# Vision tower on one core: the experts' first layer as plain float32 matmuls of 64 rows, two experts side by side

## The chip, the cores and the metric

The kernel runs on one core of one Trainium2 chip. The metric is the device time of one execution in microseconds (us). Five engines work side by side, each in its own order, and wait for each other through semaphores: TensorE (PE in the profile, its weight loads PEld), VectorE (DVE), ScalarE (ACT), GpSimd (POOL), and SyncE (SP), which issues the DMAs.

## What is computed

128 images of 64 x 64 pixels go through a small Fourier network of four layers and a head, then through attention over 64 tokens of 64 features, and at the end through a mixture of experts. The change touches the mixture alone:

```
xn = (x - mu) * rsqrt(var + EPS) * gamma + beta
logits = xn @ Wr + br
top_vals, top_idx = top_k(logits, 2);  w = softmax(top_vals)
w_full = w placed at its two experts, 0 at the other six
for e in range(8):
    h = gelu(xn @ W1[e] + b1[e])          # 64 -> 128 features
    y += (h @ W2[e] + b2[e]) * w_full[..., e, None]   # 128 -> 64
```

## The kernel before

Fourier layers and head fill the first 4,972 us or so. The stage behind them (`attention_tensor`, `attention_scalar`, `attention_vector`, one function for each engine) makes eight steps of 1,024 tokens, which lie as 8 pairs of blocks on 128 partitions. `run_steps` sets the order: the attention of step 0 alone; then, in a loop, the attention of step `it` with the experts of step `it - 1` woven in by hand; and last the experts of step 7 alone.

The experts of one step are 16 tiles, t = 0 to 15: expert e = t % 8 for one half c = t // 8 of the tokens, 512 columns. A tile has these parts, each of which carries its line:

- up (L355, PE): features times `W1[e]` into the PSUM bank `ps[t % 2]`. Features and weights are held as a float32r high part and a float32r rest, the two halves of the features one above the other on 128 partitions (`feat_hl`), the weights likewise in `w1_hl`, so that two matmuls of 128 rows, summed in the bank, make one product.
- gelu (L459, ACT): `ps[t % 2]` to `hid[t % 2]`.
- bc (L362, PE): the tokens' gate weights of expert e spread over 128 partitions into the one bank `ps[2]`.
- gw (L528, DVE): `hid` times `ps[2]` into `hidw[t % 2]`.
- down (L346, PE; L345 adds the bias ahead of the first expert): `hidw` times `W2[e]`, summed over the experts in `ps[3]`. It is issued one tile late, down(t - 1) behind bc(t).

PE waits ahead of up(t) for gw(t - 2), ahead of bc(t) for gw(t - 1), and ahead of down(t - 1) for gw(t - 1). `experts(it - 1, a, b)` in `attention` puts tiles a to b - 1 between the parts of the attention: 0 to 2 ahead of the transposes of the normed tokens (L388), 3 behind them, then the products q and k (L393, L396), 4, then v and the scores (L402, L410 to L412), 5, the transposes of the softmax (L418), 6, the product with v (L424), 7 and 8, the output product (L430), then 9 to 15, and the transposes of the experts' input (L435). ACT and DVE carry the same tiles in the same places of their own orders.

Behind the transposes of L435, ACT copies the features twice: plain (`feat_t`, L501) for the router (L440) and as the float32r high part (L502). From the high part DVE makes the low part (L605), ahead of the router's logits (L608).

Ahead of step 0 DVE writes the tables: two memsets, `pick_hl` (L638), the high parts of all `W1` into both halves (L640, two casts) and the low parts (L644, two subtractions). PE begins the stage (L331, first matmul L382) when all of it is done and the first tokens are loaded.

The Fourier part holds a matmul of the form that the change brings in: `lift` (L883) multiplies 49 rows at partition 0 and 49 rows at partition 64, plain float32, 128 columns of weights and 512 moving columns, into two PSUM banks.

Of the kernel before, what the change touches and what calls it, by code (L numbers as in the profile page):

```python
# [19 lines left out]
D, E, H = 64, 8, 128  # L20
# [6 lines left out]
def vit_tower(nc, x, p, cst, out, scratch):  # L27
    f32, i32, f32r = mybir.dt.float32, mybir.dt.int32, mybir.dt.float32r
    ALU, ACT, AX = mybir.AluOpType, mybir.ActivationFunctionType, mybir.AxisListType
# [3 lines left out]
    with ctx:  # L33
# [37 lines left out]
        z_hl = sb("z_hl", [128, 2, 2, 1024], f32r)  # L71
# [48 lines left out]
        ps = [ps_y[:, 0, :], ps_y[:, 1, :], ps_t1[:, :], ps_t2[:, :]]  # L120
# [16 lines left out]
        def wait(eng, name, value):  # L137

            if isinstance(value, int) and value <= 0:
                return  # L140
            which = s[name] if isinstance(name, str) else name
            eng.wait_ge(which, value + sum(start for other, start in primed if other is which))
# [79 lines left out]
        def work(n, rows=128):  # L222
            at = free[0]
            free[0] += n
            assert free[0] <= B * MODES, free[0]
            return big[0:rows, at:at + n]
# [4 lines left out]
        def keep(n, rows=128):  # L231
# [4 lines left out]
        TOK = PAIRS * 128  # L236
# [4 lines left out]
        r_w = keep(E, D)  # L241
        e_w1, e_w2 = keep(E * H, D).rearrange("p (e h) -> p e h", e=E), keep(E * D).rearrange("p (e d) -> p e d", e=E)
# [6 lines left out]
        d2, dist, prob, pnorm = (work(512) for _ in range(4))  # L249
        prob_t, att_t = work(TOK, D), qs_t  # L250
        h_res, nrm2, feat = work(512), work(512), work(512)
        feat_t = work(TOK, D)
        logit, expw, mask, wfull = (work(PAIRS * E) for _ in range(4))
        beats, ties = work(512), work(512)
        w_t = work(TOK, E)
# [1 line left out]
        hidw = [work(512) for _ in range(2)]  # L257
        y_t = keep(TOK, D)

        feat_hl = z_hl[:, 0, 0, :]  # L260
        w_hl = z_hl[0:40, 0, 1, :]
        pick_hl = x_hl[0:40, :, :].rearrange("p a (e h) -> p (a e) h", h=128)
        w1_hl = z_hl[:, 1, :, :].rearrange("p a (e h) -> p a e h", e=E)
        o_tok = work(512)
        a_mean, a_var, a_nt, a_rs = (work(PAIRS) for _ in range(4))
        a = {n: sem("a_" + n) for n in (
            "const", "in", "h", "nrm", "nrmt", "nrmtc", "q", "k", "v", "qc", "kc", "vc", "s", "d2", "dist", "dm", "p", "pn", "pt",
            "ptc", "at", "atc", "o", "feat", "featt", "feattc", "logit", "ex", "exc", "w", "wt", "wtc", "up", "bc", "g", "gw",
            "down", "yc", "yt", "out", "stored", "step", "ones", "qb2",
            "split", "fhigh", "flow", "wlow")}  # L270
        primed += [(a["gw"], 2), (a["down"], 2), (a["out"], 1), (a["yt"], 1), (a["yc"], 1)]
        DVE_STEPS = 70
        a_consts = []
# [51 lines left out]
        s_flat, f_flat = (t[:, :, :].rearrange("p a n -> p (a n)") for t in (ps_s, ps_f))  # L325

        def attention_tensor(pe):
            mm = nc.tensor.matmul
            pe.wait_ge(a["const"], a_consts[0])
            pe.wait_ge(a["ones"], 1)  # L330
            pe.wait_ge(a["split"], 3)  # L331

            def turn(dst, src, rows, width):

# [13 lines left out]
            def experts(i, t0, t1):  # L348
                for t in range(t0, t1):
                    c, e = t // E, t % E  # L350
                    if t == 0:
                        pe.wait_ge(a["flow"], i + 1)
                    wait(pe, a["gw"], i * 2 * E + t - 1)
                    for part in range(2):
                        last = mm(ps[t % 2][:, :], w1_hl[:, part, e, :], feat_hl[:, 512 * c:512 * c + 512],  # L355
                                  start=(part == 0), stop=(part == 1))
                    last.then_inc(a["up"], 1)
                    wait(pe, a["gw"], i * 2 * E + t)
                    if t == 0:
                        wait(pe, a["out"], i)  # L360
                        pe.wait_ge(a["wlow"], i + 1)
                    mm(ps[2][:, :], pick_hl[:, e, :], w_hl[:, 512 * c:512 * c + 512], start=True, stop=True).then_inc(a["bc"], 1)  # L362
                    if t:
                        down(i, t - 1)
                    if t == 2 * E - 1:
                        down(i, t)
# [8 lines left out]
            def attention(it, both):  # L375
# [61 lines left out]
                    turn_sum(it - 1)  # L437
                pe.wait_ge(a["feattc"], it + 1)
                for n in range(PAIRS):
                    last = mm(bank_a[:, E * n:E * n + E], feat_t[:, 128 * n:128 * n + 128], r_w, start=True, stop=True)  # L440
                last.then_inc(a["logit"], 1)
                pe.wait_ge(a["flow"], it + 1)
                pe.wait_ge(a["w"], it + 1)
                turn(f_flat, wfull, 128, E).then_inc(a["wt"], 1)

# [3 lines left out]
        def attention_scalar(act):  # L449
# [20 lines left out]
            def attention(it, both):  # L470
# [27 lines left out]
                    experts(it - 1, 7, 2 * E)  # L498
                act.wait_ge(a["featt"], it + 1)
                wait(act, a["down"], 2 * E * it)  # L500
                af(feat_t, f_flat[0:D, :], ACT.Copy).then_inc(a["feattc"], 1)  # L501
                af(feat_hl[0:D, :], f_flat[0:D, :], ACT.Copy).then_inc(a["fhigh"], 1)  # L502
                act.wait_ge(a["ex"], it + 1)
                af(expw, mask, ACT.Exp).then_inc(a["exc"], 1)
                act.wait_ge(a["wt"], it + 1)
# [5 lines left out]
        def attention_vector(dve, newton):  # L511
# [30 lines left out]
            def attention(it, both):  # L542
# [58 lines left out]
                v_.tensor_tensor(groups(feat), groups(feat), row(beta), ALU.add).then_inc(a["feat"], 1)  # L601
                if both:
                    add_sum(it - 1)
                dve.wait_ge(a["fhigh"], it + 1)
                v_.tensor_tensor(feat_hl[D:128, :], f_flat[0:D, :], feat_hl[0:D, :].bitcast(f32), ALU.subtract  # L605
                                 ).then_inc(a["flow"], 1)
                dve.wait_ge(a["logit"], it + 1)
                link(v_.tensor_tensor(groups(logit, E), groups(ps_s[:, 0, 0:PAIRS * E], E), row(r_b), ALU.add))  # L608

# [26 lines left out]
            dve.wait_ge(a["split"], 1)  # L636
            for r in (slice(0, E), slice(32, 32 + E)):
                v_.tensor_copy(pick_hl[r, :, :], pick)  # L638
            for r in (slice(0, D), slice(D, 2 * D)):
                last = v_.tensor_copy(w1_hl[r, 0, :, :], e_w1)  # L640
            last.then_inc(a["split"], 1)
            dve.wait_ge(a["split"], 2)
            for r in (slice(0, D), slice(D, 2 * D)):
                last = v_.tensor_tensor(w1_hl[r, 1, :, :], e_w1, w1_hl[0:D, 0, :, :].bitcast(f32), ALU.subtract)  # L644
            last.then_inc(a["split"], 1)
            run_steps(dve, attention, last_experts)
            add_sum(STEPS - 1)
# [874 lines left out]
```

## Time and profile before

| what | before |
|---|---|
| median of 3 runs | 5721.86 us (5716.95 to 5734.56) |
| the profiled execution's own time | 5729.41 us |
| its span | 5727.7 us |
| PE busy in the span | 5285.1 us (92%) |
| DVE busy | 4230.7 us (74%) |
| ACT busy | 3896.4 us (68%) |
| mean granted TensorE clock | 0.967 |
| TensorE's granted clock in the last seven of 40 slices, in tenths | 9 8 7 7 8 8 8 |

A plain float32 matmul stands in the trace as two weight loads and two matmuls (two passes); a float32r matmul as one of each. In rows of the timeline, neighbours of one line are merged: "x4" is four matmul records, the first number is the start, the second the length up to the end of the last. Ends of matmuls are modelled, so what a matmul costs its engine is read from its start to the start of the next one. The granted clock is 1.00 at TensorE's 2.4 GHz and 0.50 at 1.2 GHz.

### The profile page before, as it was taken

The page shows a single profiled execution, that of the slowest core. Times are in us where ns is not written, and L with a number is a line of the kernel's source. Part 1 is how long each engine was busy: PE and PEld are TensorE (multiplying, and loading weights), DVE is VectorE, ACT ScalarE, POOL GpSimd, SP SyncE. Part 2 cuts the span into 40 slices and gives each one's busy share as a digit, 9 for nine tenths or more (in the row PEclk, how much of TensorE's full clock was granted, in tenths as well). Part 3 has the DMA queues.
Part 4 walks back from the last instruction along what each step waited for, and adds up shares of the span by engine and source line. Part 5 has one row for each costly group of instructions (what it writes and reads, how often), then busy time and mean ns, then how long its engine had stood idle before and what let it go on. Part 6 is the DMA issues. An engine that isn't in the chain of part 4 may idle for free.

```text
span 5727.7 us, 135011 instructions
## 1 busy us (share of the span) xinstructions
PE 5285.1 (92%) x43556; PEld 2997.1 (52%) x43556; DVE 4230.7 (74%) x7712; ACT 3896.4 (68%) x6261; POOL 630.8 (11%) x943
## 2 busy tenths in 40 slices
PE   5887789999999999999999999999999999868778
PEld 2444456666666666666666654433333333334443
DVE  5888899999998999999999975555555555454553
ACT  5898776788666788666888656677777777523333
POOL 0133100233000233000233000000000000000000
PEclk9999999999999999999999999999999999877888
DMA  1334467667676667677676762221111111000000
GB/s 65 124 137 148 137 189 215 217 215 230 200 228 206 217 215 230 201 228 221 211 228 224 210 183 70 75 60 51 46 52 52 52 52 52 13 4 4 7 7 4
DMA packets 397185, 756.31 MB, mean 132 GB/s; under 512 B 245041, under 2 KB 303410, under 8 KB 331322
## 3 DMA queue, kind: packets, MB, share of 16 engines
q1 hardware_dynamic: 377402, 704.04, 38.8%
q0 software_dynamic: 19456, 48.01, 3.7%
q8 instruction: 194, 3.18, 0.2%
q14 instruction: 133, 1.09, 0.1%
HBM read 397.49 MB, written 354.42 MB: 131 GB/s over the span
## 4 chain that ended last, share of the span: by engine, by line
PE 81%; DVE 9%; issue 5%; ACT 3%; SPq 1%; DVEq 0%; ACTq 0%; DMA 0%
PE ps_y L914 18%; PE ps_y L907 9%; PE ps_t L926 9%; PE ps_t L1016 8%; PE ps_t L935 8%; PE ps_f L948 4%; PE ps_f L1001 3%; PE ps_s L893 3%; PE ps_f L986 3%; PE ps_s L961 3%; PE ps_t L1025 2%; PE ps_t L346 2%; PE ps_y L883 2%; ACT big L1169 1%; PE ps_f L336 1%
## 5 line engine op out<-in xcount | busy, mean ns | idle before, releaser
L1146 ACT ACTIVATE big<-ps_y 128x512 f32<-128x512 f32 x1280 | 777.0, 607 | 762.2 <-PE ps_y L914 699.6
L914 PEld LDWEIGHTS ps_y<-conv_now,big 128*128 128x128 f32 x8192 | 993.2, 191 | 520.2 <-issue 520.2
L1309 DVE TENSOR_REDUCE big<-big 128x16 f32<-128x512 f32 x1280 | 841.8, 679 | 522.5 <-ACT big L1146 522.3
L914 PE MATMUL ps_y<-conv_now,big 128*128 128x128 f32 x8192 | 1147.2, 283 | 0.0
L1302 DVE TENSOR_TENSOR big<-big 128x512 f32<-128x512 f32 x1280 | 932.1, 748 | 69.3 <-PE ps_t L926 62.2
L1155 ACT ACTIVATE big<-ps_t 128x512 f32<-128x512 f32 x1024 | 622.4, 608 | 334.2 <-PE ps_t L935 328.5
L926 PE MATMUL ps_t<-ident,big 128*128 128x128 f32 x5120 | 790.5, 277 | 43.9 <-DVE big L1302 42.5
L1162 ACT ACTIVATE big<-ps_t,g_now 128x512 f32<-128x512 f32 x1024 | 809.0, 790 | 9.3 <-PE ps_t L926 8.0
L1150 ACT ACTIVATE big<-ps_y 128x512 f32<-128x512 f32 x1280 | 780.1, 609 | 0.0
L926 PEld LDWEIGHTS ps_t<-ident,big 128*128 128x128 f32 x5120 | 587.6, 142 | 260.9 <-issue 204.8
L935 PE MATMUL ps_t<-ident,big 128*128 128x128 f32 x4096 | 654.4, 283 | 55.9 <-ACT big L1155 55.9
L935 PEld LDWEIGHTS ps_t<-ident,big 128*128 128x128 f32 x4096 | 453.6, 142 | 435.5 <-issue 312.5
L1016 PE MATMUL ps_t<-big,fc_w 128*64 128x512 f32 x2048 | 552.3, 618 | 4.2 <-issue 3.3
L1289 DVE STREAM_TRANSPOSE big<-ps_f 128x1024 f32<-128x1024 f32 x256 | 508.3, 1986 | 27.6 <-issue 26.9
L1174 ACT ACTIVATE big<-ps_t,fc_b 128x512 f32<-128x512 f32 x512 | 355.6, 695 | 115.6 <-PE ps_t L1016 115.6
L948 PE MATMUL ps_f<-big,c_fwh 64*32 64x512 f32 x4096 | 355.8, 599 | 53.1 <-issue 33.7
L829 POOL COPY x_out<-fw_sb 128x312 f32<-128x312 f32 x256 | 107.2, 448 | 2542.8 <-DVE fw_sb L1295 2542.8
L1351 DVE COPY w_raw<-ps_t 128x512 f32<-128x512 f32 x256 | 177.1, 692 | 229.1 <-PE ps_t L926 229.1
L1169 ACT ACTIVATE big<-ps_f,fc_b 128x1024 f32<-128x1024 f32 x256 | 287.4, 1123 | 60.2 <-PE ps_s L1007 59.2
L1001 PE MATMUL ps_f<-w_raw,fc_w 32*128 32x512 f32 x1024 | 289.5, 641 | 4.8 <-issue 4.8
L1007 PE MATMUL ps_s<-w_raw,fc_w 32*128 32x512 f32 x1024 | 289.5, 641 | 0.5 <-DVE fw_sb L1295 0.5
L1169 ACT ACTIVATE big<-ps_s,fc_b 128x1024 f32<-128x1024 f32 x256 | 288.3, 1126 | 0.0
(180 smaller groups left out, 6419.0 us busy)
## 6 DMA issues: line engine op xcount, KB each, us to landing
hstore<-big SPq DMA_DIRECT2D x256, 1024.0 KB, 4.0
big<-hstore SPq DMA_DIRECT2D x256, 1024.0 KB, 5.3
xmodes<-x_out SPq DMA_DIRECT2D x128, 312.0 KB, 4.4
y_kt<-ymodes SPq DMA_DIRECT2D x512, 78.0 KB
ymodes<-y_st SPq DMA_DIRECT2D x192, 144.0 KB, 3.0
mix_room<-xmodes SPq DMA_DIRECT2D x48, 336.0 KB, 7.1
mix_room<-xmodes SPq DMA_DIRECT2D x48, 288.0 KB, 6.2
ymodes<-y_st SPq DMA_DIRECT2D x64, 192.0 KB, 3.4
```

The lines of the kernel that those rows point to most:

```text
L914: last = mm(ps_y[:, wh, 128 * b:128 * b + 128], h_in[k // 2][:, at:at + 128], conv_now[:, :], start=False, stop=(b == 3))
L926: last = nc.tensor.transpose(ps_t1[:, 128 * b:128 * b + 128], xhat[wh][:, 128 * b:128 * b + 128], ident[:, :])
L935: last = nc.tensor.transpose(ps_t2[:, 128 * b:128 * b + 128], h_new[k // 2][:, at:at + 128], ident[:, :])
L948: last = mm(ps_f[at:at + 32, odd, :], c_fwh[r, :], h_px[2 * odd + wh][r, :], start=True, stop=True)
L1016: last = mm(ps_t2[64 * i:64 * i + 64, :], fc2_w[:, :], gelu1[2 * pr + i], start=True, stop=True)
L1146: af(y_sq[wh], ps_y[:, wh, :], ACT.Square).then_inc(s["sq_done"], 1)
L1150: af(y_sb[2 * k + wh], ps_y[:, wh, :], ACT.Copy).then_inc(s["y_read"], 1)
L1155: af(h_px[2 * (k % 2) + wh], ps_t2[:, :], ACT.Copy).then_inc(s["px_done"], 1)
L1162: af(h_new[k // 2][:, at:at + 512], ps_t1[:, :], ACT.Identity if kind == "stem" else ACT.Gelu, bias=g_now[:, 1:2], scale=g_now[:, 0:1]).th ...
L1169: af(h_new[0][:, 1024 * half:1024 * half + 1024], src, ACT.Gelu, bias=fc1_b[:, :]).then_inc(s["g1_done"], 1)
L1302: v_.tensor_tensor(groups(xhat[wh]), groups(y_sb[2 * k + wh]), rstd[:, k // 2, at:at + 16].unsqueeze(2).to_broadcast([128, 16, 32]), ALU.m ...
L1309: v_.tensor_reduce(ss[:, k // 2, at:at + 16], groups(y_sq[wh]), AX.X, ALU.add).then_inc(s["ss_done"], 1)
```

## The change

The high and low parts of features and weights are gone. ACT writes the transposed features as plain float32 twice, to partitions 0 to 63 and to 64 to 127 of `feat_t`. DVE lays the weights out once as `w1_pair`: the even experts on partitions 0 to 63, the odd ones on 64 to 127. At every even t, PE makes up(t) from the upper 64 rows and up(t + 1) from the lower 64, one plain float32 matmul each, into `ps[0]` and `ps[1]`; at an odd t there is no up. Ahead of a pair it now waits for gw(t - 2) and for gelu(t - 1). DVE's step L605 is gone, and PE's waits on it (L352, L442) are now on ACT's second copy.

```
@@ attention_tensor, experts
                 for t in range(t0, t1):
                     c, e = t // E, t % E
                     if t == 0:
-                        pe.wait_ge(a["flow"], i + 1)
-                    wait(pe, a["gw"], i * 2 * E + t - 1)
-                    for part in range(2):
-                        last = mm(ps[t % 2][:, :], w1_hl[:, part, e, :], feat_hl[:, 512 * c:512 * c + 512],
-                                  start=(part == 0), stop=(part == 1))
-                    last.then_inc(a["up"], 1)
+                        pe.wait_ge(a["fcopy"], i + 1)
+                    if t % 2 == 0:
+                        wait(pe, a["gw"], i * 2 * E + t - 1)
+                        wait(pe, a["g"], i * 2 * E + t)
+                        for half in range(2):
+                            r = slice(D * half, D * half + D)
+                            mm(ps[half][:, :], w1_pair[r, e // 2, :], feat_t[r, 512 * c:512 * c + 512], start=True, stop=True
+                               ).then_inc(a["up"], 1)
                     wait(pe, a["gw"], i * 2 * E + t)
@@ attention_scalar
-                af(feat_t, f_flat[0:D, :], ACT.Copy).then_inc(a["feattc"], 1)
-                af(feat_hl[0:D, :], f_flat[0:D, :], ACT.Copy).then_inc(a["fhigh"], 1)
+                af(feat_t[0:D, :], f_flat[0:D, :], ACT.Copy).then_inc(a["feattc"], 1)
+                af(feat_t[D:2 * D, :], f_flat[0:D, :], ACT.Copy).then_inc(a["fcopy"], 1)
@@ attention_vector
-                dve.wait_ge(a["fhigh"], it + 1)
-                v_.tensor_tensor(feat_hl[D:128, :], f_flat[0:D, :], feat_hl[0:D, :].bitcast(f32), ALU.subtract
-                                 ).then_inc(a["flow"], 1)
                 dve.wait_ge(a["logit"], it + 1)
...
-            for r in (slice(0, D), slice(D, 2 * D)):
-                last = v_.tensor_copy(w1_hl[r, 0, :, :], e_w1)
-            last.then_inc(a["split"], 1)
-            dve.wait_ge(a["split"], 2)
-            for r in (slice(0, D), slice(D, 2 * D)):
-                last = v_.tensor_tensor(w1_hl[r, 1, :, :], e_w1, w1_hl[0:D, 0, :, :].bitcast(f32), ALU.subtract)
+            for half in range(2):
+                last = v_.tensor_copy(w1_pair[D * half:D * half + D, :, :],
+                                      e_w1.rearrange("p (e t) h -> p t e h", t=2)[:, half])
             last.then_inc(a["split"], 1)
```

The order of PE in the loop, from tile 1's bc to the products k, before the change (L355 up, L362 bc, L345 and L346 down, L336 transposes, L393 q, L396 k; L142 and L387 are waits against a register):

```order
L362 MATMUL ps_t<-z_hl,x_hl 128x512
L142 REGISTER_ALU
L345 MATMUL ps_t<-big,wslot 64x512
L346 MATMUL ps_t<-big,wslot 64x512
L355 MATMUL ps_y<-z_hl 128x512 x2
L142 REGISTER_ALU
L362 MATMUL ps_t<-z_hl,x_hl 128x512
L346 MATMUL ps_t<-big,wslot 64x512
L387 REGISTER_ALU
L336 MATMUL ps_f<-ident,big 64x128 x8
L355 MATMUL ps_y<-z_hl 128x512 x2
```

And the same place in the changed kernel (its lines: L357 up, L363 bc, L344 and L345 down, L335 transposes):

```order
L363 MATMUL ps_t<-z_hl,x_hl 128x512
L142 REGISTER_ALU
L344 MATMUL ps_t<-big,wslot 64x512
L345 MATMUL ps_t<-big,wslot 64x512
L357 MATMUL ps_y<-big 128x512 x2
L142 REGISTER_ALU
L363 MATMUL ps_t<-z_hl,x_hl 128x512
L345 MATMUL ps_t<-big,wslot 64x512
L388 REGISTER_ALU
L335 MATMUL ps_f<-ident,big 64x128 x8
L142 REGISTER_ALU
```

What moved: up of tile 3 stood behind the transposes and is now ahead of them, beside up of tile 2. "x2" was one product in two float32r matmuls and is now two products of one plain float32 matmul each.

The order of PE from the transposes of the softmax (L336) to the output product (L430), before:

```order
L336 MATMUL ps_s<-ident,big 64x128 x8
L355 MATMUL ps_y<-z_hl 128x512 x2
L142 REGISTER_ALU
L362 MATMUL ps_t<-z_hl,x_hl 128x512
L346 MATMUL ps_t<-big,wslot 64x512
L424 MATMUL ps_f<-big 64x64 x16
L355 MATMUL ps_y<-z_hl 128x512 x2
L142 REGISTER_ALU
L362 MATMUL ps_t<-z_hl,x_hl 128x512
L346 MATMUL ps_t<-big,wslot 64x512
L355 MATMUL ps_y<-z_hl 128x512 x2
L142 REGISTER_ALU
```

And in the changed kernel (L425 is the product with v):

```order
L335 MATMUL ps_s<-ident,big 64x128 x8
L357 MATMUL ps_y<-big 128x512 x2
L142 REGISTER_ALU
L363 MATMUL ps_t<-z_hl,x_hl 128x512
L345 MATMUL ps_t<-big,wslot 64x512
L425 MATMUL ps_f<-big 64x64 x16
L142 REGISTER_ALU
L363 MATMUL ps_t<-z_hl,x_hl 128x512
L345 MATMUL ps_t<-big,wslot 64x512
L357 MATMUL ps_y<-big 128x512 x2
L142 REGISTER_ALU
```

What moved: up of tile 7 now stands with up of tile 6, ahead of the product with v; ahead of tile 8's up stand bc and down only.

## Rows read from the trace of the kernel before

**Rows 1.** Timeline of PE, `lift` at full and at low clock: start us, us, what.

```profile
299.40 1.13 PE L883 MATMUL ps_y<-big 49*128 49x512 f32 x4
300.46 0.66 PE L935 MATMUL ps_t<-ident,big 128*128 128x128 f32 x4
...
305.19 2.08 PE L883 MATMUL ps_y<-big 49*128 49x512 f32 x4
307.20 1.11 PE L935 MATMUL ps_t<-ident,big 128*128 128x128 f32 x4
```

**Rows 2.** Timeline of PE, one tile of the last experts, low clock.

```profile
5691.41 1.22 PE L355 MATMUL ps_y<-z_hl 128*128 128x512 f32 x2
5692.56 0.79 PE L362 MATMUL ps_t<-z_hl,x_hl 40*128 40x512 f32 x1
...
5695.18 1.22 PE L355 MATMUL ps_y<-z_hl 128*128 128x512 f32 x2
```

**Rows 3.** Timeline of all engines, one tile of the last experts, full clock.

```profile
5713.24 0.73 PE L355 MATMUL ps_y<-z_hl 128*128 128x512 f32 x2
5713.90 0.49 PE L362 MATMUL ps_t<-z_hl,x_hl 40*128 40x512 f32 x1
5714.01 0.69 ACT L459 ACTIVATE big<-ps_y,wslot 128x512 f32<-128x512 f32 x1 [1.40 <-PE ps_y L355]
5714.33 1.07 PE L346 MATMUL ps_t<-big,wslot 128*64 128x512 f32 x2
5714.73 0.69 DVE L528 TENSOR_TENSOR big<-big,ps_t 128x512 f32<-128x512 f32 x1 [1.40 <-ACT big L459]
5715.33 0.73 PE L355 MATMUL ps_y<-z_hl 128*128 128x512 f32 x2
```

**Rows 4.** Timelines of PE and ACT in one step; in brackets idle time before, and its releaser.

```profile
5340.15 1.22 PE L355 MATMUL ps_y<-z_hl 128*128 128x512 f32 x2
...
5364.73 1.93 PE L336 MATMUL ps_s<-ident,big 128*64 128x128 f32 x16 [3.25 <-DVE big L587]
...
5370.80 1.02 ACT L496 ACTIVATE big<-ps_f 64x1024 f32<-64x1024 f32 x1 [2.51 <-PE ps_f L424]
5371.72 0.67 ACT L459 ACTIVATE big<-ps_y,wslot 128x512 f32<-128x512 f32 x1
```

**Rows 5.** Timelines of PE and DVE, end of a step: tile 12's bc, low part, logits.

```profile
5301.77 0.50 PE L362 MATMUL ps_t<-z_hl,x_hl 40*128 40x512 f32 x1 [1.77 <-DVE big L528]
...
5317.92 1.90 PE L440 MATMUL ps_s<-wslot,big 64*128 64x8 f32 x16
...
5318.84 1.22 DVE L605 TENSOR_TENSOR z_hl<-ps_f,z_hl 64x1024 fp32r<-64x1024 f32 x1
5320.09 0.22 DVE L608 TENSOR_TENSOR big<-ps_s,wslot 128x64 f32<-128x64 f32 x1
```

**Rows 6.** Timeline ahead of step 0, and its windows (last columns: clock, DMA share, GB/s).

```profile
4977.93 1.39 DVE L640 CAST z_hl<-wslot 64x1024 fp32r<-64x1024 f32 x2
4979.35 2.45 DVE L644 TENSOR_TENSOR z_hl<-wslot,z_hl 64x1024 fp32r<-64x1024 f32 x2
4982.05 1.97 PE L382 MATMUL ps_s<-ident,big 64*64 64x64 f32 x32 [8.51 <-DVE z_hl L644]
...
4979.80:4982.00 2.20, 0.00 (x0) 0.00 (x0) 1.98 (x2) 0.00 (x0) 0.00 (x0) 0.50 0.00 1
```

**Rows 7.** Timeline of DVE, the first copy of steps 2, 3 and 7.

```profile
5150.38 0.69 DVE L571 COPY big<-ps_s 128x512 f32<-128x512 f32 x1
...
5247.02 0.69 DVE L571 COPY big<-ps_s 128x512 f32<-128x512 f32 x1
...
5588.29 0.69 DVE L571 COPY big<-ps_s 128x512 f32<-128x512 f32 x1
```

**Rows 8.** Windows (PE busy follows the length; clock third from the end); PE in step 2.

```profile
5181.88:5212.60 30.72, 29.32 (x89) 15.61 (x89) 8.85 (x15) 7.25 (x10) 0.00 (x0) 0.50 0.00 0
...
5673.40:5700.70 27.30, 26.97 (x36) 7.80 (x36) 5.00 (x8) 5.55 (x9) 0.00 (x0) 0.50 0.00 0
...
5183.28 3.65 PE L336 MATMUL ps_s<-ident,big 128*64 128x128 f32 x16 [3.23 <-DVE big L587]
```

More of the change, by code:

```diff
@@ L251, in vit_tower @@
         h_res, nrm2, feat = work(512), work(512), work(512)
-        feat_t = work(TOK, D)
+        feat_t = work(TOK)
+        w1_pair = work(E // 2 * H).rearrange("p (e h) -> p e h", h=H)
         logit, expw, mask, wfull = (work(PAIRS * E) for _ in range(4))
@@ L258, in vit_tower @@
         y_t = keep(TOK, D)
-        feat_hl = z_hl[:, 0, 0, :]
         w_hl = z_hl[0:40, 0, 1, :]
         pick_hl = x_hl[0:40, :, :].rearrange("p a (e h) -> p (a e) h", h=128)
-        w1_hl = z_hl[:, 1, :, :].rearrange("p a (e h) -> p a e h", e=E)
         o_tok = work(512)
@@ L269, in vit_tower @@
             "down", "yc", "yt", "out", "stored", "step", "ones", "qb2",
-            "split", "fhigh", "flow", "wlow")}
+            "split", "fcopy", "wlow")}
         primed += [(a["gw"], 2), (a["down"], 2), (a["out"], 1), (a["yt"], 1), (a["yc"], 1)]
@@ L330, in attention_tensor @@
             pe.wait_ge(a["ones"], 1)
-            pe.wait_ge(a["split"], 3)
+            pe.wait_ge(a["split"], 2)
             def turn(dst, src, rows, width):
@@ L439, in attention @@
                 for n in range(PAIRS):
-                    last = mm(bank_a[:, E * n:E * n + E], feat_t[:, 128 * n:128 * n + 128], r_w, start=True, stop=True)
+                    last = mm(bank_a[:, E * n:E * n + E], feat_t[0:D, 128 * n:128 * n + 128], r_w, start=True, stop=True)
                 last.then_inc(a["logit"], 1)
-                pe.wait_ge(a["flow"], it + 1)
+                pe.wait_ge(a["fcopy"], it + 1)
                 pe.wait_ge(a["w"], it + 1)
```

## The prediction

> **What bounds the kernel now.** The change touches only the last eighth of the execution: the eight steps of attention and experts, from about 4,978 us to the end. Everything ahead of that keeps its time, so the whole question is what these 750 us do. I read three views of them: the timeline of PE beside those of ACT and DVE through one step and through the last tiles, the windows with the granted clock, and the starts of DVE's first copy of each step, which give the steps' lengths.
>
> They show that no engine bounds the stage throughout. (a) When the experts of step 7 run alone, PE runs without a pause: at low clock a tile takes 5695.18 - 5691.41 = 3.77 us [rows 2], at full clock 2.09 us [rows 3]. (b) Inside the loop PE is the bound from tile 1's bc to the end of the scores, then the softmax on ACT and DVE is (PE stands idle 3.25 us ahead of the transposes of the softmax [rows 4]), then PE again up to the output product, then DVE's two normalisations, during which PE waits for DVE at tile 12's bc for 1.77 us [rows 5]. Only a saving in PE's stretches can move the end. (c) The granted clock is at its lower level for long parts of this stage, whether PE is idle or not: in 27.30 us of the last tiles PE is busy for 26.97 and the clock stays at 0.50 [rows 8].
>
> The sum is made against the profiled execution's own 5729.41 us, of which 5727.7 are the span. That is 7.55 us above the median of the three runs, so the change in time is carried over to the median, 5721.86.
>
> **The change, part by part.**
>
> *The pair.* An up is now 0.66 us of PE at full clock (5713.90 - 5713.24 [rows 3]) and 1.15 at low clock (5692.56 - 5691.41 [rows 2]). The new pair is not in the trace of the experts, but `lift` is the same form: two plain float32 matmuls of up to 64 rows, one over the other in the array, 128 weight columns, 512 moving columns, two PSUM banks. Its four passes take 300.46 - 299.40 = 1.06 us until the next matmul starts, and 307.20 - 305.19 = 2.01 at low clock [rows 1]. So a pair saves 2 x 0.66 - 1.06 = 0.26 us at full clock and 2 x 1.15 - 2.01 = 0.29 at low clock. Over 64 pairs that is 17 to 19 us, if every one lay on the path. Most don't, and the pairing moves work as well.
>
> Between the matmuls of `lift` and the full-height one behind it the trace shows no pause: the next starts 0.07 us ahead of the end of the last [rows 1]. The Trainium skill, "TensorEngine Tiling (Array Packing)", Key Properties, says that changing the tiling mode drains the array, which each pair does twice. By that rule each switch would lose that overlap, and what it makes of the time is the last of the rivals.
>
> *The steps of the loop.* From tile 1's bc to the scores: up(2) becomes the pair (2, 3), up(3) goes, up(4) becomes the pair (4, 5). Up(2) lies in low clock in the steps traced (1.22 long [rows 4]), so this is (2.01 - 1.15) - 0.66 + (1.06 - 0.66) = +0.60 us. Where the clock is already full it is 0.40 - 0.66 + 0.40 = +0.14; and at best, if DVE's normed tokens still come last and hide the first pair, -0.26. Up(5), which leaves the place behind the scores, gains nothing: it stood ahead of the 3.25 us of idle time [rows 4]. From the softmax to the product with v: up(6) becomes the pair (6, 7), +0.40. From that product to the output product: up(7) goes (-0.66), up(8) becomes the pair (8, 9) (+0.40), and the pair now waits for the gelu of tile 7. ACT makes it behind its copy of the product, from 5371.72 to 5372.39; The product's end is at about 5370.7, just ahead of that copy's start [rows 4]; PE would be there 0.43 + 1.00 us later (bc and down [rows 3]), at 5372.1, so it waits about 0.3 us. Together +0.07. In the rest of the step DVE is the bound and nothing changes. Thus the loop loses more by computing odd tiles early, ahead of something that is waited for, than it wins by the pair.
>
> *DVE's low part of the features.* L605 takes 1.22 us, but the router's matmuls end at 5317.92 + 1.90 = 5319.82 anyway, and L608 starts at 5320.09 [rows 5]. Taking L605 away brings L608 forward by 0.2 us at most; PE's wait for it was long over. The ACT copy to the lower partitions takes the place of the copy that is there, and hides behind the router's matmuls as that one does.
>
> So a step changes by +0.60 + 0.40 + 0.07 - 0.2 = +0.87 us, or, at the lower bound, -0.26 + 0.40 + 0.07 - 0.2 = 0.0; seven steps: 0 to +6.1 us. I take +0.3 a step, +2.1 us, because the steps seem to be held at a length: after one of 96.6 us (5247.02 - 5150.38) the next four take (5588.29 - 5247.02) / 4 = 85.3 each [rows 7], and a step whose PE work comes later meets less of a stretch of low clock. Step 0 has no experts; of L605 it gains 0.2.
>
> *The last tiles.* Up(1) falls into a wait. For the other seven pairs the saving is 0.29 at low clock. At full clock PE now gets to the second bc too early: the pair's end (1.13 behind its start [rows 1]), ACT's start (0.04), gelu to gw (5714.73 - 5714.01 = 0.72), gw (0.69) and PE's start (0.05) make 2.63 us, while PE has 1.06 + 0.43 + 1.00 = 2.49 us of work till then [rows 1, 3]. Two tiles take 2.63 + 1.43 = 4.06 instead of 4.18, a saving of 0.12. At 3.6 pairs in the 27.3 us of low clock and 3.4 at full, the saving is 1.0 + 0.4 = 1.4 us, with bounds of 0.8 and 2.0 (all at one level).
>
> *Ahead of step 0.* PE waits for L644 till 4982.05 [rows 6]. Instead of 1.39 + 2.45 us DVE now has two copies of half the size; each takes at most the 0.69 us of a cast, so they end by 4977.93 + 1.39 = 4979.3. Next comes the load of the first tokens, whose packets have landed by 4979.8 [rows 6]. So -2.2 us; if the strided copies were as slow as the subtractions, -1.6.
>
> The sum: -2.2 - 0.2 + 2.1 - 1.4 = -1.7 us, with bounds of -4.4 and +3.4. From 5721.86 that is 5720.2 us. A measurement of this kernel can tell about 0.3%, 17 us, from no change; this is far inside.
>
> **The rivals.**
>
> *The low clock goes away sooner (faster).* A pair keeps the array fed with fewer pauses for weights, so that the stretches at 0.50 in which PE is busy could end sooner. For it: they make up much of the stage's time. Against it: in the 27.3 us of the last tiles the clock stayed low through seven tiles without a pause [rows 8], and the pair is only a quarter of the work. If the 27.3 us become 10, 17.3 / 3.77 = 4.6 tiles win 1.68 us each, 7.7 us; if the one step of 96.6 us comes down to 85.3, that is 11.3 more [rows 7]. With the sum: 5721.86 - 1.7 - 19 = 5701 us.
>
> *The idle time behind the scores grows and the clock falls in it (slower).* In the step of 96.6 us the clock fell at 5181.88, in the 3.23 us of idle time ahead of the transposes of the softmax, and stayed low for 30.72 us [rows 8]; that is where the 11.3 us went. The change takes up(5) out of the work ahead of that idle time, so that 3.25 becomes 3.9 us in every step. It decides from the second step on in which it happens: two cost 22.6 us. With two more such steps: 5743 us. Against it: the four equal steps have nearly the same idle time and kept their clock [rows 4, 7].
>
> *The two halves don't run side by side (slower, and the change doesn't do what it says).* Four passes one after the other at the 0.50 us of a down's pass [rows 3] make 2.0 us, 0.7 more than two ups at full clock. Four pairs a step on the path and seven at the end: 35 x 0.7 = +24 us, 5744 us. `lift` speaks against it.
>
> *The array drains at each change of its division.* 128 switches of 0.07 us [rows 1], all on the path, are +9 us: 5729 us. The Trainium skill's rule on tiling modes, above, is this one; by the row it is not seen.
>
> **How the numbers follow.** The forecast has 0.72, the sooner clock 0.12, the longer idle time 0.10, no overlap 0.03, drains 0.03. The forecast and the drains lie within 0.3%: same 0.75, faster 0.12, slower 0.13. The range: bounds of the sum, 5717 to 5725, widened by what the runs of before differ (5 below and 13 above the median), and then to half of the first two rivals, 5703 to 5737.
>
> **What would show it.** Of the pair: four passes, about 1.06 us from start to next start at full clock, in equal starts two by two. Of the loop: steps of 85 to 87 us, 3.5 to 4 us of idle time ahead of the softmax's transposes, the pair (8, 9) waiting for ACT. Of the start: the first matmul of step 0 at about 4979.9. At the end: 4.06 us for two tiles at full clock, 7.3 at low. The prediction is wrong if pairs take 2 us, or if the time at 0.50 in this stage differs by more than 20 us from before.

## The result, and the profile after

| what | before | changed |
|---|---|---|
| median, on the same chip | 5732.31 us (7 runs, 5716.95 to 5736.59) | 5710.47 us (7 runs, 5707.55 to 5715.56) |
| ratio to before, 95% interval | 1 | 0.9968 (0.9956 to 0.9980) |
| span of the profiled execution | 5727.7 us | 5708.8 us |
| mean granted TensorE clock | 0.967 | 0.965 |

The change makes the kernel 0.32% faster. That is inside the range of 5703 to 5737 us and, just, past the 0.3% that bounded "no change". The forecast of 5720.2 us had given only 1.7 us to the change; against the seven runs of before it is 21.8. The times of before also spread over 20 us, those of the changed kernel over 8. Part of such a spread lies ahead of the stage: in the fourteen profiled executions of all the kernels of this document the head, which no edit touches, ends between 4974.4 and 4986.7 us. So two single executions are better compared by their stages than by their whole times. The three runs at hand for the prediction had a median 10 us below that of the seven.

The windows of the changed kernel, one for each step from DVE's first copy (L572) to the next and the last from there to the end: length, then busy time of PE, PEld, DVE, ACT, POOL, and behind them clock, DMA share and GB/s. They answer to [rows 7].

```profile
4987.72:5067.08 79.36, 40.90 (x300) 31.72 (x300) 31.69 (x81) 16.56 (x17) 0.00 (x0) 0.55 0.02 4
5067.08:5152.44 85.36, 67.11 (x396) 33.81 (x396) 42.55 (x98) 30.42 (x38) 0.00 (x0) 0.82 0.03 7
5152.44:5237.77 85.33, 67.07 (x396) 33.80 (x396) 42.57 (x97) 30.42 (x38) 0.00 (x0) 0.82 0.03 6
...
5493.77:5579.10 85.33, 67.08 (x396) 33.88 (x396) 42.57 (x97) 30.42 (x38) 0.00 (x0) 0.82 0.03 6
5579.10:5708.78 129.68, 102.66 (x460) 43.44 (x460) 54.27 (x114) 41.73 (x56) 0.00 (x0) 0.85 0.02 4
```

Windows of before: the two steps that [rows 7] leave out, the long step, one steady step and the last stretch:

```profile
4984.06:5061.26 77.20, 38.02 (x298) 30.89 (x298) 32.90 (x81) 16.46 (x17) 0.00 (x0) 0.58 0.02 4
5061.26:5150.38 89.12, 72.82 (x396) 37.83 (x396) 43.77 (x98) 30.93 (x38) 0.00 (x0) 0.81 0.03 7
5150.38:5247.02 96.64, 80.57 (x396) 41.63 (x396) 43.79 (x99) 30.93 (x38) 0.00 (x0) 0.74 0.02 5
...
5332.30:5417.63 85.33, 68.14 (x396) 35.43 (x396) 43.80 (x98) 30.70 (x38) 0.00 (x0) 0.88 0.03 6
...
5588.29:5727.72 139.43, 115.99 (x462) 50.02 (x462) 55.48 (x115) 42.92 (x56) 0.00 (x0) 0.82 0.02 4
```

So the 18.9 us between the two spans are: step 0 takes 2.2 us more; the step of 89.1 us is gone (-3.8), and that of 96.6 too (-11.3); the four steps that were steady are 85.3 us in both kernels; the last stretch is 129.7 us instead of 139.4 (-9.7). Ahead of that, step 0 begins 1.65 us sooner behind the end of the head, whose own end happens to lie 5.3 us later in the profiled run (4979.7 instead of 4974.4). No steady step got shorter; the irregular ones and the end did.

The timeline of PE in the changed kernel's last experts (L357 the pair, L363 bc, L345 down), two tiles across the rise of the clock and two at full clock, against [rows 2] and [rows 3]:

```profile
5670.44 2.08 PE L357 MATMUL ps_y<-big 64*128 64x512 f32 x4
5671.53 1.40 PE L363 MATMUL ps_t<-z_hl,x_hl 40*128 40x512 f32 x1
5672.85 1.07 PE L345 MATMUL ps_t<-big,wslot 128*64 128x512 f32 x2
...
5675.44 1.13 PE L357 MATMUL ps_y<-big 64*128 64x512 f32 x4
5676.01 0.79 PE L363 MATMUL ps_t<-z_hl,x_hl 40*128 40x512 f32 x1
5676.73 1.07 PE L345 MATMUL ps_t<-big,wslot 128*64 128x512 f32 x2
5678.07 0.49 PE L363 MATMUL ps_t<-z_hl,x_hl 40*128 40x512 f32 x1 [0.27 <-DVE big L529]
5678.49 1.07 PE L345 MATMUL ps_t<-big,wslot 128*64 128x512 f32 x2
5679.49 1.13 PE L357 MATMUL ps_y<-big 64*128 64x512 f32 x4
```

Four passes have the length of `lift`'s [rows 1]. But bc starts 0.57 us behind the pair, within its second passes: pair and bc together take 5676.73 - 5675.44 = 1.29 us, and at low clock 5672.85 - 5670.44 = 2.41. Two tiles take 5679.49 - 5675.44 = 4.05 us, because PE then waits 0.27 us for the gated hidden layer.

The windows of the last experts, which answer to [rows 8]:

```profile
5665.96:5672.78 6.82, 6.82 (x10) 1.66 (x10) 0.69 (x1) 0.23 (x1) 0.00 (x0) 0.50 0.00 0
5672.78:5706.90 34.12, 29.27 (x86) 9.12 (x85) 10.32 (x15) 9.80 (x16) 0.00 (x0) 1.00 0.01 3
```

Where before stood 27.30 us at 0.50, the changed kernel has 6.82, and full clock to the end of the experts.

In a steady step of the loop (L335 the softmax's transposes, answering to [rows 4]), by the timeline of PE:

```profile
5354.52 3.65 PE L335 MATMUL ps_s<-ident,big 128*64 128x128 f32 x16 [3.90 <-DVE big L588]
...
5364.53 1.13 PE L357 MATMUL ps_y<-big 64*128 64x512 f32 x4 [0.34 <-ACT big L460]
...
5387.62 0.50 PE L363 MATMUL ps_t<-z_hl,x_hl 40*128 40x512 f32 x1 [2.38 <-DVE big L529]
```

The idle time ahead of the softmax's transposes is 3.90 us instead of 3.25, and the pair (8, 9) waits 0.34 us for ACT. The wait of 1.77 us at tile 12's bc [rows 5] is gone there, but tile 15's bc, which also waited 1.77 us before, now waits 2.38 us for DVE: where PE is sooner done, it waits longer.

Ahead of step 0 (all engines, against [rows 6]):

```profile
4983.24 0.85 DVE L638 COPY big<-wslot 64x512 f32<-64x512 f32 x2
...
4985.71 1.98 PE L383 MATMUL ps_s<-ident,big 64*64 64x64 f32 x32 [6.86 <-DMA big<-tok]
```

DVE's two copies take 0.85 us in all, and PE then waits for the load of the first tokens.

### The profile page after: what moved, and what is told of

Its sections match the earlier page's. It is cut to its first block, busy times and chain, and to the rows that moved or that the text cites. A ratio compares the mean times of both kernels' runs of the same rounds, so it can differ in the third digit from the quotient of the medians.

```text
span 5708.8 us, 135064 instructions
## 1 busy us (share of the span) xinstructions
PE 5258.3 (92%) x43556; PEld 2977.8 (52%) x43556; DVE 4218.1 (74%) x7702; ACT 3886.6 (68%) x6261; POOL 630.3 (11%) x943
## 4 chain that ended last, share of the span: by engine, by line
PE 81%; DVE 8%; issue 5%; ACT 3%; SPq 1%; DVEq 0%; DMA 0%; ACTq 0%
PE ps_y L909 18%; PE ps_y L902 9%; PE ps_t L921 9%; PE ps_t L930 8%; PE ps_t L1011 8%; PE ps_f L943 4%; PE ps_f L996 4%; PE ps_s L888 3%; PE ps_f L981 3%; PE ps_s L956 3%; PE ps_t L1020 2%; PE ps_y L878 2%; PE ps_t L345 1%; ACT big L1164 1%; DVE big L1297 1%
## 5 line engine op out<-in xcount | busy, mean ns | idle before, releaser
L1157 ACT ACTIVATE big<-ps_t,g_now 128x512 f32<-128x512 f32 x1024 | 805.4, 787 | 10.4 <-PE ps_t L921 8.9
```

The lines of the kernel that those rows point to most:

```text
L1157: af(h_new[k // 2][:, at:at + 512], ps_t1[:, :], ACT.Identity if kind == "stem" else ACT.Gelu, bias=g_now[:, 1:2], scale=g_now[:, 0:1]).th ...
```

## The experiments

Each ratio is to before, run beside it on the same chip. "Stage" is the time from the first copy of step 0 to the end of the span: 743.7 us before, 721.1 changed.

**The change again.**

> The changed kernel once more, beside the others on the same chip. Clock theory: 0.3 to 0.4% below the kernel before (some 15 to 22 us), all of it in the stretch from the first copy of step 1 to the end, with steps of 85.3 us throughout where the kernel before also has steps of 89 to 97 us, and a last stretch (first copy of step 7 to the end) some 10 us shorter. Work theory (64 pairs save 0.27 us each on the path): every step shorter by about 2 us. Start theory (what matters is only that the stage starts 1.7 us earlier, and so meets the clock's changes elsewhere): a gain that comes and goes between runs.

5712.36 us, ratio 0.9966 (0.9953 to 0.9979). Steps of 79.3 and then 85.3 us, last stretch 129.7: the same picture on another chip, where 26 runs of before spread from 5715.69 to 5740.53. The gain is real and small.

**The order alone.** Before, with its float32r matmuls issued for two tiles at a time:

```
+                    if t % 2 == 0:
+                        wait(pe, a["gw"], i * 2 * E + t - 1)
+                        wait(pe, a["g"], i * 2 * E + t)
+                        for half in range(2):
+                            for part in range(2):
+                                last = mm(ps[half][:, :], w1_hl[:, part, e + half, :], feat_hl[:, 512 * c:512 * c + 512], ...)
```

> The kernel before, with only the order changed: at even t both ups are issued together, still as two float32r matmuls of 128 rows each, with the waits of the changed kernel. Clock theory: the gain comes with the denser form, not with the order, so no gain here; with the later scores it is 0 to 0.2% slower than before. Work theory: each step loses what moved work costs, 0.66 us ahead of the product with v and 0.66 ahead of the scores, minus what stood there, so about 1 us a step: 5 to 8 us slower. Start theory: no change, as the start is that of before.

5719.85 us, ratio 0.9982 (0.9971 to 0.9992). Its windows, two of the later steps and the last stretch:

```profile
5327.94:5415.11 87.17, 70.97 (x397) 37.73 (x396) 43.81 (x99) 30.55 (x38) 0.00 (x0) 0.80 0.03 6
5415.11:5501.42 86.31, 67.94 (x396) 36.98 (x396) 43.80 (x99) 30.20 (x38) 0.00 (x0) 0.86 0.03 6
...
5587.37:5718.50 131.13, 107.48 (x461) 50.37 (x460) 55.49 (x115) 41.96 (x56) 0.00 (x0) 0.84 0.02 4
```

The order by itself, with no PE work saved, ends the 96.6 us step and takes 8.3 us from the last stretch; none of the three expectations had a gain here. From step 2 on it pays 0.6 to 1.8 us a step. That fits the loop's working in the prediction (an odd tile's up, computed early, stands ahead of something that is waited for), but these steps also have a clock of 0.80 to 0.86 instead of 0.88, and no run tells the two apart.

**The pairs in one place only.** Both forms of the data are made; the experts of step 7 alone use the pairs, or those in the loop alone:

```
+                    if isinstance(i, int):      # step 7; "not isinstance" in the other kernel
+                        ... the pair at even t
+                    else:
+                        ... two float32r matmuls at every t
...
+                act.wait_ge(a["feattc"], it + 1)
+                af(feat_t[D:2 * D, :], feat_t[0:D, :], ACT.Copy).then_inc(a["fcopy"], 1)
```

> Pairs only in the experts of step 7, which run alone behind the loop; the loop keeps its float32r ups, and both forms of features and weights are made (2 more copies ahead of step 0, one more ACT copy a step). Clock theory: only the last stretch gets shorter, by 8 to 10 us where the kernel before spends some 27 us of it at low clock; the steps keep lengths of 85 to 97 us. Work theory: 8 pairs, -2 us. Start theory: no gain, the start is 1 us later than before.

> Pairs only in the loop; the experts of step 7 keep their float32r ups. Same data as in the kernel with pairs at the end only. Clock theory: steps of 85.3 us throughout, no step of 89 or 97, so 8 to 15 us of gain, and the last stretch keeps the 139 us of before. Work theory: 56 pairs of 0.27 us, -15 us, spread evenly over the steps. Start theory: no gain.

Pairs last: 5722.33 us, ratio 0.9979 (0.9968 to 0.9991). Pairs in the loop: 5721.68 us, 0.9985 (0.9976 to 0.9994). The windows, first of the kernel with pairs in step 7's experts, then of that with pairs in the loop:

```profile
5159.97:5253.16 93.19, 76.10 (x396) 40.09 (x396) 43.80 (x99) 31.95 (x39) 0.00 (x0) 0.78 0.03 6
...
5594.61:5724.98 130.37, 104.82 (x462) 45.48 (x462) 55.49 (x115) 43.04 (x57) 0.00 (x0) 0.87 0.02 4
```

```profile
5146.82:5232.30 85.48, 66.40 (x396) 33.81 (x396) 43.80 (x99) 31.40 (x39) 0.00 (x0) 0.86 0.03 6
...
5573.63:5713.07 139.44, 113.70 (x460) 48.35 (x460) 55.48 (x115) 43.60 (x57) 0.00 (x0) 0.81 0.02 4
```

The two halves of the gain come apart. With the pairs at the end only, an irregular step of 93 us stays and the last stretch is short; with the pairs in the loop only, the steps are even and the last stretch has its 139.4 us. The two gains, 0.21% and 0.15%, add up to about that of the change; the two profiled stages are 12.9 and 17.1 us shorter than that of before, together more than the change's 22.6, so the sum holds only roughly. In both kernels DVE still makes the low part of the features (L605): with the pairs in the loop the steps are 85.3 us all the same, so the even steps don't come from that step of DVE's being gone.

**PE's waits filled.** Matmuls of the identity with itself, whose results nobody reads, in the places where PE waits, added to before, to the changed kernel, and to the last experts of before alone:

```
+            def fill(dst, count):
+                for n in range(count):
+                    at = 128 * (n % 4)
+                    mm(dst[:, at:at + 128], ident[:, :], ident[:, :], start=True, stop=True)
...
+                fill(ps_s[:, 0, :], 12)     # ahead of the softmax's transposes
+                fill(ps_f[:, 0, :], 18)     # ahead of the gate weights; 6 to 10 ahead of bc of tiles 0, 1, 12, 15
```

> The kernel before, with useless matmuls (identity by identity, 128 rows, 128 columns) put into PE's waits of the stage: 6 ahead of tile 0's bc, 8 ahead of tile 1's, 7 ahead of tile 12's and of tile 15's, 12 ahead of the softmax's transposes, 18 ahead of the gate weights' transposes; they write banks that are free there. Clock theory: the clock stays at 1.00 for most of the stage, a step takes 79 to 81 us instead of 85.3 or more, the last stretch 118 to 122 instead of 139; 50 to 65 us faster than the kernel before. Work theory and start theory: what PE does while it waits is worth nothing, 0 to 10 us slower.

> The changed kernel with the same useless matmuls in the same waits. With the clock at full in both, what is left between this and the other filled kernel is the change's own work. Clock theory: the two are equal within 5 us (0 to +0.2 us a step, about -1.5 us at the end, -1.7 at the start), though without the useless matmuls they are 19 us apart. Work theory: this one is 15 us faster than the other, as without them. Start theory: equal.

> The kernel before with useless matmuls in the last experts alone, 10 ahead of tile 0's bc and 8 ahead of tile 1's. Clock theory: the 27 us at low clock after these waits go away, the last stretch falls from 139 to 124 to 130 us, so 9 to 15 us faster; the steps stay as in the kernel before. Work theory: 0 to 2 us slower. Start theory: no change.

Before, filled: 5670.82 us, ratio 0.9889 (0.9873 to 0.9906). Changed, filled: 5662.98 us, 0.9874 (0.9858 to 0.9891). Before, filled at the end only: 5717.22 us, 0.9975 (0.9964 to 0.9986), with steps of 89.1 and 96.7 us as ever, here the steps 2 and 3 instead of 1 and 2, and a last stretch of 129.1. A steady step and the last stretch of before, filled throughout, and behind them the long step and the last stretch of before filled at the end only:

```profile
5306.77:5385.86 79.09, 75.89 (x512) 47.31 (x512) 43.71 (x98) 30.66 (x38) 0.00 (x0) 0.98 0.03 7
...
5545.08:5667.90 122.82, 114.35 (x602) 61.81 (x602) 55.40 (x115) 42.87 (x56) 0.00 (x0) 0.98 0.02 4
```

```profile
5241.36:5338.03 96.67, 80.56 (x396) 41.69 (x396) 43.79 (x99) 30.87 (x38) 0.00 (x0) 0.74 0.02 5
...
5593.97:5723.08 129.11, 107.97 (x498) 51.43 (x498) 55.49 (x115) 42.84 (x56) 0.00 (x0) 0.91 0.02 4
```

In the first of these PE does more and the step is 6.2 us shorter, since the clock is 0.98 of full instead of 0.88. That is worth 62 us, three times the change. With the waits filled in both kernels the change brings 8 us by the medians, with intervals that overlap; that is between the 5 us of the clock theory and the 15 of the work theory. By the profiled stages it brings nothing: 675.3 us for before, filled, and 679.2 for the changed kernel, filled, whose steps of 79 to 81 us are at 0.92 to 0.96. Whether the PE work that the pairs save is worth anything once the waits are filled is not shown.

**The earlier start taken back.** The changed kernel with before's casts and subtractions put back ahead of step 0, their results unused:

```
...
+            for r in (slice(0, D), slice(D, 2 * D)):
+                v_.tensor_copy(spare[r, 0, :, :], e_w1)
+            for r in (slice(0, D), slice(D, 2 * D)):
+                v_.tensor_tensor(spare[r, 1, :, :], e_w1, e_w1, ALU.subtract)
```

> The changed kernel with the two casts and two subtractions of the kernel before put back ahead of step 0, their results not used: the stage starts some 2.4 us later than in the changed kernel, and all else is the changed kernel. Clock theory: steps of 85.3 us and a last stretch of about 130 us again, so only the 2.4 us of the start are lost: 5712 to 5716 us. Work theory: the same. Start theory: the gain goes, the time is that of the kernel before, 5720 to 5735.

5714.56 us, ratio 0.9968 (0.9951 to 0.9986). The profiled execution took 5720.02 us, as its head ended 7.0 us later than the changed kernel's; its stage takes 721.1 us, as there. Step 0 begins 10.55 us behind the head instead of 8.05, and takes 77.2 us instead of 79.4: the later start is almost all given back in step 0 (87.7 us for both together, against 87.4). Steps of 86.8, 85.4 and then 85.3 us, last stretch 130.5. So a start 2.5 us later does not bring the steps of 89 and 97 us back.

**The pair in one half of the array.** Both matmuls of a pair read the upper 64 rows, so the odd experts get the even ones' weights, and the weights of the odd ones are left out of the result:

```
-                            r = slice(D * half, D * half + D)
+                            r = slice(0, D)
```

> The changed kernel, but both matmuls of a pair read the upper 64 rows (weights of the even expert and features on partitions 0 to 63), so that they can't run side by side; the odd experts get the weights of the even ones. Theory 1 (the two halves run at the same time, and what is left of the pair's gain is PE time): the four passes of a pair take about 4 x 0.50 = 2.0 us at full clock (0.50 is a pass of the down) where they took 1.06 to the bc's end less 0.3; the last seven pairs make the last stretch some 7 x 0.9 = 6 us longer (129.7 to 136), the loop gets four pairs of 0.9 longer a step if PE's path sets its length (85.3 to about 88.9), so 5712 + 6 + 25 = about 5743. Theory 2 (the steps of the loop are held at 85.3 us whatever a us or three of PE work does): the steps stay at 85.3 to 86, the last stretch alone gets longer, about 5718 to 5722. Theory 3 (the halves never ran side by side): no row changes, pair 1.06, 5712.

5836.90 us, ratio 1.0176 (1.0161 to 1.0192), far more than any of the numbers expected. Its timeline of PE at low and at full clock, and its windows, two steps and the stretch from the first of these rows to the fourth:

```profile
5790.30 3.78 PE L357 MATMUL ps_y<-big 64*128 64x512 f32 x4
5793.10 1.41 PE L363 MATMUL ps_t<-z_hl,x_hl 40*128 40x512 f32 x1
5794.44 1.97 PE L345 MATMUL ps_t<-big,wslot 128*64 128x512 f32 x2
...
5818.09 1.98 PE L357 MATMUL ps_y<-big 64*128 64x512 f32 x4
5819.51 0.80 PE L363 MATMUL ps_t<-z_hl,x_hl 40*128 40x512 f32 x1
5820.24 1.07 PE L345 MATMUL ps_t<-big,wslot 128*64 128x512 f32 x2
```

```profile
5470.60:5565.39 94.79, 82.05 (x398) 39.29 (x396) 42.57 (x97) 30.75 (x38) 0.00 (x0) 0.77 0.03 6
5565.39:5671.93 106.54, 93.61 (x395) 45.44 (x396) 42.57 (x97) 30.64 (x38) 0.00 (x0) 0.66 0.02 5
...
5790.30:5818.09 27.79, 27.74 (x33) 7.37 (x32) 4.12 (x6) 4.60 (x7) 0.00 (x0) 0.50 0.00 1
```

Pair and bc take 5820.24 - 5818.09 = 2.15 us at full clock, which is five times 0.43, the start to next start of a bc; in the changed kernel they take 1.29, three times 0.43. So the two halves do run at the same time. The Trainium skill, "TensorEngine Tiling (Array Packing)", Key Properties, says that different tiles work independently and in parallel; these rows agree. At 0.86 us for each of 64 pairs PE's own loss is 55 us at full clock; at low clock it would be 5794.44 - 5790.30 - 2.41 = 1.73 a pair, 111 us. The stage lost 848.8 - 721.1 = 127.7, more than either. The clock fell for the other work as well, to 0.50 in a stretch in which PE was busy for 27.74 of 27.79 us, which is the likely reason. The steps are not held at 85.3 us either.

**The bc at full height.** Gate weights and their selectors on 128 rows, the added ones zero:

```
-        w_hl = z_hl[0:40, 0, 1, :]
-        pick_hl = x_hl[0:40, :, :].rearrange("p a (e h) -> p (a e) h", h=128)
+        w_hl = z_hl[:, 0, 1, :]
+        pick_hl = x_hl[:, :, :].rearrange("p a (e h) -> p (a e) h", h=128)
```

> The changed kernel with the bc's weights and moving rows made 128 high instead of 40 (the added rows are zero), everything else as it is. If the bc overlaps the second passes of the pair because it needs only a part of the array's rows, it now starts when the pair is done: 1.06 us behind the pair's start instead of 0.57, and pair and bc take 1.49 us instead of 1.29, at low clock 2.7 instead of 2.41. In the last experts that 0.2 us goes into the wait for the hidden layer's product at full clock (4.05 to 4.06 us for two tiles), so the time stays within 3 us of the changed kernel, about 5712 to 5716. If the overlap is only how the ends and starts are recorded, the bc goes on starting 0.57 us behind the pair and nothing changes.

5710.76 us, ratio 0.9966 (0.9952 to 0.9979): no difference from the change. Its timeline of PE in the last experts, and two steps of its windows:

```profile
5673.57 1.13 PE L357 MATMUL ps_y<-big 64*128 64x512 f32 x4
5674.63 0.50 PE L363 MATMUL ps_t<-z_hl,x_hl 128*128 128x512 f32 x1
5675.06 1.07 PE L345 MATMUL ps_t<-big,wslot 128*64 128x512 f32 x2
```

```profile
5407.20:5491.89 84.69, 65.54 (x396) 33.42 (x396) 42.57 (x98) 30.43 (x38) 0.00 (x0) 0.88 0.03 6
5491.89:5577.86 85.97, 66.57 (x396) 32.83 (x396) 42.56 (x97) 30.43 (x38) 0.00 (x0) 0.86 0.03 6
```

The overlap is real: a bc of full height starts 1.06 us behind the pair and the two take 1.49 us. Added up over the clock's records from the first copy of step 0 to the end of the span, the stage spends 232 us at 0.50 instead of 294, and the time is the same. (The 300, 239 and 147 us of the expectations take in some us on either side.) Half of these 62 us, 31, would be gained if all of the time at 0.50 held up the end; the bc that now starts later behind its pair costs 64 x 0.20 = 13 us at full clock. So the total at low clock is not by itself what is paid for; that it counts where it lies is the reading that is left, and no run tests it alone.

**More filling.** The filled changed kernel with 18 useless matmuls instead of 12 ahead of the softmax's transposes, 11 instead of 8 ahead of tile 1's bc, and 5 new ones each ahead of the bc of tiles 10, 11 and 13; and then the first filling with the tall bc:

```
-                fill(ps_s[:, 0, :], 12)
+                fill(ps_s[:, 0, :], 18)
...
+                    if t in (10, 11, 13) and not isinstance(i, int):
+                        fill(ps_s[:, 1, :], 5)
```

> The changed kernel with more useless matmuls in PE's waits than the filled one before: 18 instead of 12 ahead of the transposes of the softmax, 11 instead of 8 behind the first pair, 5 more ahead of the bc of tiles 10, 11 and 13. If what is left of the low clock (146.8 us of the stage, falling behind waits of 0.5 to 0.9 us) still costs time, the steps go from 79 to 81 us to about 78 and the time from 5663 to about 5655. If the filled kernel is already bound by ACT and DVE, the added matmuls only stand in the way: 5663 to 5670.

> The filled changed kernel with the bc 128 rows high (the added rows are zero), so both edits together. The tall bc alone took the stage's time at the lower clock from 300 to 239 us without changing the time; the fills alone took it to 147 and the time to 5663. If what is left at the lower clock in the filled kernel still lies on PE's path (its steps vary between 79.1 and 80.9 us with where it falls), less of it gives even steps of 79 us and about 5655 to 5660. If it lies in PE's waits, or the 0.2 us more of each pair and bc cost as much, the time stays at 5661 to 5671.

More filling: 5680.03 us, ratio 0.9907 (0.9892 to 0.9923), 17 us slower than with less of it. Tall bc and the first filling: 5663.02 us, 0.9897 (0.9877 to 0.9917), level with the filled changed kernel. A step of the first at full clock throughout:

```profile
5390.97:5470.48 79.51, 77.14 (x562) 48.58 (x562) 42.48 (x97) 30.42 (x38) 0.00 (x0) 1.00 0.03 7
```

With the clock at 1.00 the step still takes 79.5 us and not the 78 expected, with PE busy for 77.14 of them: it seems that the matmuls put in the way, and the other engines, now make the length. The first filling is about as far as this goes; no kernel run is faster than the filled changed kernel, 1.26% under before.

## Why the prediction came out as it did

**The pair** takes the 1.06 us forecast only with a matmul of full height behind it; its starts come two by two, as forecast. In `lift` such a matmul stands behind the pair, and the 1.06 us hold 0.20 us that a bc of 40 rows doesn't pay (1.29 - 0.43 = 0.86). I read [rows 1] as showing no pause, because the next start came ahead of a modelled end. The rule of the Trainium skill that I set against that row ("TensorEngine Tiling (Array Packing)", Key Properties, on the drain at a change of mode) agrees with the 0.20 us behind the pair with the tall bc; from a 40-row bc to the full-height down, none is seen: 5678.49 - 5678.07 = 0.42 us, and 0.43 from the tall bc to its down. In the changed kernel the rival of the drains has no place.

**The sum's step that failed** is the one that held the clock as it was: "At 3.6 pairs in the 27.3 us of low clock and 3.4 at full, the saving is 1.0 + 0.4 = 1.4 us", and the loop's "+0.3 a step, +2.1 us" for all seven steps. The two tiles at full clock came out at 4.05 us for the forecast 4.06. But the 27.3 us did not stay: 6.82 us of them were left, and the last stretch lost 9.7 us, not 1.4. In the loop the steady steps changed by 0.0 us, as "held at a length" said; the two irregular ones, which I had left in the sum as they were, lost 15.1.

**The rival that happened** is "the low clock goes away sooner". Its arithmetic was good: with the measured stretch it gives (27.30 - 6.82) / 3.77 x 1.68 = 9.1 us at the end, and 11.3 for the long step. What failed is its chance of 0.12, and its reason, that a pair has fewer pauses for weights, is not borne out: the order alone, with the ups of before, and the filling end the same low stretch. I weighed it down with "the clock stayed low through seven tiles without a pause ... and the pair is only a quarter of the work". The runs show how easily that stretch ends: the order alone, the pairs at the end alone and the filling at the end alone each leave 129 to 131 us of the 139.4. The steps of 89 to 97 us appear in before, and where its matmuls and order stand in the loop (pairs last, filling last), and in no kernel that has the pairs side by side, or the new order, there. The rival's 5701 us was lower than 5710 because it was laid on a median of three runs that stood 10 us below the seven.

**That the time lies in the range is in good part luck.** The sum's own bounds, a change of -4.4 to +3.4 us or 5717 to 5725 us, both miss; the range holds because it was widened to half of this rival. And two errors partly cancel: the change was taken 20.1 us too small, the time of before 10.4 us too low, so that the forecast stands only 9.7 us off.

**The other rival of the clock**, the longer idle time behind the scores, also happened, as a mechanism: 3.90 us as forecast, and the clock falls in it in every step. The windows of the changed kernel around it:

```profile
5351.93:5358.76 6.83, 4.25 (x18) 3.78 (x20) 2.36 (x5) 3.16 (x4) 0.00 (x0) 0.50 0.00 0
5358.76:5375.82 17.06, 15.26 (x79) 6.79 (x76) 8.32 (x17) 5.95 (x9) 0.00 (x0) 1.00 0.00 0
```

It comes back after 6.83 us, not after the 30.72 of [rows 8] on which the rival's price stood, and the step keeps its 85.3 us. The clock of 0.82 instead of 0.88 costs the step nothing that its length shows; probably most of it is lost where PE waits for DVE or ACT anyway.

**Ahead of step 0** the -2.2 us came out as -1.65: the copies were quicker than their bound, but the load of the first tokens ended last, as PE's wait for it shows. Step 0 gave it back, with +2.2 us where -0.2 was forecast; the late start says so. The net is nothing.

**The test I had set**, that the prediction is wrong if the stage's time at 0.50 differs by more than 20 us, was a poor one: added up over the clock's records it rose from 283 to 294 us while the stage got 22.6 us shorter, and fell to 232 with the tall bc while nothing changed. By this test alone the prediction would stand.

What stays open is why the clock recovers within 7 us in one kernel and stays low for 27 in another, with PE busy throughout in both. The Trainium skill, "TensorE: Matmul & The Clock Gate", in its section "HAM oscillation — how this bites in real kernels", tells of a kernel whose clock falls in each wait of PE for a DMA, and advises to order such a loop so that PE stays warm. The filled kernels agree that the waits matter, with 62 us. The 27.30 us of [rows 8], and the 27.79 us of the pair in one half of the array, show the low level without a wait in them. Open too is why kernels as different as before, the changed one, that with the late start and, on the mean of two steps, that with the tall bc settle at 85.3 us a step; it is no floor, as the filled ones show, and not fixed, as the order alone shows.

## What to carry to other kernels

Where a stage runs part of its time at the lower clock, cost an edit at both levels and then ask whether the low stretch itself survives the edit: here 1.7 us were forecast from durations and 22 came from stretches that went away. Look first at the irregular steps of an otherwise regular loop, and at a long low stretch in which the engine has no wait, since a change of order alone can end them, as it did here; give that case a larger share than 0.12. And before saving matmul time in such a stage, try filling the waits of TensorE: it was worth three times as much as the change, until the filling itself stood in the way.

## What the runs showed of the hardware that was not expected

A matmul of 40 rows behind a pair of 64-row matmuls runs into the pair: 1.29 us for both, and 1.49 when it has 128 rows, the 88 added ones zero. Two plain float32 matmuls of 64 rows in the two halves of the array take the time of one: three units of 0.43 us with the bc, and five when both stand in one half. Useless matmuls shortened a steady step from 85.3 to 79.1 us. And matmuls that kept PE busier, in one half of the array, had a lower clock (0.63 to 0.77 over its steps of 94 to 110 us) than the same work side by side (0.82).
